# Weights kept resident, earlier loads between sequences, and a bias moved from TensorE to an eviction, in an attention and expert-FFN layer

### Which function is being tuned?

```python
# attention; x: 2048 tokens x 1024
q = (x @ Wq + bq).reshape(..., 8, 128) + pe;  kv = x @ Wkv + bkv;  k = k + pe
probs = softmax(causal(q @ k.T / sqrt(128)))
x = layernorm(x + (probs @ v) @ Wo)
# FFN; groups of 32 tokens, es = 128 expert-sets of hidden size 32
logits = einsum('bntd,des->bntes', grouped, Wc) + bc + tie
perm = (logits == max(logits, axis=tokens of the group))
permuted = einsum('bntd,bntes->bnesd', grouped, perm)
inner = relu(einsum('bnesd,esdf->bnesf', permuted, W1) + b1)
result_permuted = einsum('bnesf,esdf->bnesd', inner, W2) + b2
x = layernorm(x + einsum('bnesd,bntes->bntd', result_permuted, perm))
```

### Which lines change?

- w_q gets a place of its own and is loaded once, ahead of the first sequence; w_kv moves into the region of the x tiles.
- The loads of xT and w_kv of the next sequence wait for the last scatter (and the last relu), no longer for the stores; the first write of x2 waits for these stores.
- The bias b1 is laid out on the host as 128x2048 and added where e1p is first written (pass 0); the 128 bias products of pass 3 go.
- Each w_2t load is cut into four, two for each half of the expert-sets; TensorE waits for the second half at r = 32.
- To make room, the causal mask shrinks from 2048 to 896 columns, read at a shifting offset, and c_tie is loaded in each sequence after w_o.

The diff, with one line of context:

```diff
     dbc = nc.dram_tensor("bc", [128, 1], F32, kind="ExternalInput").ap()
-    db1 = nc.dram_tensor("b1", [1, 128 * 32], F32, kind="ExternalInput").ap()
+    db1 = nc.dram_tensor("b1", [128, 2048], F32, kind="ExternalInput").ap()
     db2 = nc.dram_tensor("b2", [128, 1024], F32, kind="ExternalInput").ap()
...
     dident = nc.dram_tensor("ident", [128, 128], BF16, kind="ExternalInput").ap()
-    dzl = nc.dram_tensor("zl", [128, 4 * 512], BF16, kind="ExternalInput").ap()
+    dzl = nc.dram_tensor("zl", [128, 896], BF16, kind="ExternalInput").ap()
     dy = nc.dram_tensor("y", [NSEQ, T, cfg.D], F32, kind="ExternalOutput").ap()
...
 
-    o = [18 * 1024]
+    o = [17 * 1024]
     def bump(n):
...
     c_ident = at("c_ident", [128, 128], BF16, bump(256))
-    c_zl = at("c_zl", [128, 4 * 512], BF16, bump(4 * 512 * 2))
+    c_zl = at("c_zl", [128, 896], BF16, bump(896 * 2))
     c_bq = at("c_bq", [128, CH], F32, bump(CH * 4))
...
     c_bc = at("c_bc", [128, 1], F32, bump(4))
-    c_b1 = at("c_b1", [1, 128 * 32], BF16, bump(128 * 32 * 2))
+    c_b1 = at("c_b1", [128, 2048], BF16, bump(2048 * 2))
     c_b2 = at("c_b2", [128, 1024], BF16, bump(2048))
-    c_tie = at("c_tie", [1, T], BF16, bump(T * 2))
     c_ones1 = at("c_ones1", [1, 128], BF16, bump(256))
-    c_onesb = at("c_onesb", [1, 64], BF16, bump(128))
     c_eps = at("c_eps", [128, 1], F32, bump(4))
...
 
+    w_q = at("w_q", [128, CH * 1024], BF16, bump(CH * 1024 * 2))
     r1 = bump(NT * 1024 * 4)
     x2 = at("x2", [128, NT * 1024], F32, r1)
-    w_q = at("w_q", [128, CH * 1024], BF16, r1)
-    w_kv = at("w_kv", [128, CH * 256], BF16, r1 + CH * 1024 * 2)
 
...
     x2t_stage = at("x2t", [128, 8 * 512], BF16, r2)
+    c_tie = at("c_tie", [1, T], BF16, r2 + 16384)
     w_o = at("w_o", [128, CH * 1024], BF16, r2)
...
     xtile = [at(f"xtile{i}", [128, 1024], F32, r5 + i * 4096) for i in range(2)]
+    w_kv = at("w_kv", [128, CH * 256], BF16, r5)
     xtile_bf = at("xtile_bf", [128, 4096], BF16, r5)
...
     for dst, src in [(c_pe, dpehi), (c_ident, dident), (c_zl, dzl), (c_bq, dbq),
-                     (c_bk, dbk), (c_bvb, dbvb), (c_bc, dbc), (c_tie, dtie),
+                     (c_bk, dbk), (c_bvb, dbvb), (c_bc, dbc),
                      (c_ones1, dones1)]:
...
     inc("gpsimd", "sGW", 16, lambda e: e.dma_start(out=w_c, in_=dwc))
+    inc("gpsimd", "sGW", 16, lambda e: e.dma_start(out=w_q, in_=dwq))
     ld_all = now("sLD")
...
     inc("vector", "sDVE", 1, lambda e: e.memset(c_negC[:, :], -cfg.CSHIFT))
-    inc("vector", "sDVE", 1, lambda e: e.memset(c_onesb[:, :], 1.0))
     ones_mark = inc("vector", "sDVE", 1, lambda e: e.memset(
...
     prev_relu = None
+    prev_stores = None
 
...
     for s in range(NSEQ):
-        gwait("gpsimd", "R1w")
         gwait("gpsimd", "R2xT")
         wait("gpsimd", now("sGW"))
+        if prev_relu is not None:
+            wait("gpsimd", prev_relu)
+        if s == 0:
+            wait("gpsimd", consts_v)
         mk_xT = inc("gpsimd", "sGW", 16, lambda e, s=s: e.dma_start(
...
             in_=dxT[s].rearrange("(c p) t -> p c t", p=128)))
-        mk_wq = inc("gpsimd", "sGW", 16, lambda e: e.dma_start(out=w_q, in_=dwq))
         mk_wkv = inc("gpsimd", "sGW", 16, lambda e: e.dma_start(out=w_kv, in_=dwkv))
...
         mk_wo = inc("gpsimd", "sGW", 16, lambda e: e.dma_start(out=w_o, in_=dwo))
+        mk_tie = inc("gpsimd", "sGW", 16, lambda e: e.dma_start(out=c_tie, in_=dtie))
 
...
                         pT[ping][:, :], pT[ping][:, :],
-                        c_zl[:, j * 512: j * 512 + 512], ALU.mult))
+                        c_zl[:, (3 - j) * 128: (3 - j) * 128 + 512], ALU.mult))
                     mask_m[kc] = mv
...
             av = epi["av"]
-            wait("tensor", mk_wo)
+            wait("tensor", mk_tie)
             wait("tensor", av)
...
                 xs = XTS[tt % 2]
-                if qb == 0 and t4 == 0 and prev_relu is not None:
-                    wait("sync", prev_relu)
+                if qb == 0 and t4 == 0:
+                    wait("sync", p1_done)
                 gwait("sync", ("xt", tt % 2))
...
                 wait("vector", wv); wait("vector", xv)
+                if qb == 0 and t4 == 0 and s > 0:
+                    wait("vector", prev_stores)
                 rv2 = inc("vector", "sDVE", 1, lambda e, tt=tt: e.tensor_tensor(
...
         gw1 = {0: inc("gpsimd", W1S[0], 16, lambda e: e.dma_start(out=w_1[0], in_=dw1[0]))}
-        gw2 = {0: inc("gpsimd", W2S[0], 16, lambda e: e.dma_start(out=w_2t[0], in_=dw2[0]))}
+        def w2t_load(q4, part):
+            c0 = 0 if part == 0 else 2048
+            sem = "sW20" if part == 0 else "sW21"
+            inc("gpsimd", sem, 16, lambda e, q4=q4, c0=c0: e.dma_start(
+                out=w_2t[0][:, c0: c0 + 2048], in_=dw2[q4][:, c0: c0 + 2048]))
+            return inc("gpsimd", sem, 16, lambda e, q4=q4, c0=c0: e.dma_start(
+                out=w_2t[0][:, 4096 + c0: 4096 + c0 + 2048],
+                in_=dw2[q4][:, 4096 + c0: 4096 + c0 + 2048]))
+        gw2 = {0: w2t_load(0, 0)}
+        gw2b = {0: w2t_load(0, 1)}
         wait("scalar", ln1)
+        wait("tensor", mk_tie)
         for tb in range(NQB):
...
                         for cc in range(2):
-                            first = (qq == 0 and b == 0 and cc == 0)
-                            stop = (cc == 1) and (q4 < 3)
                             e1v = inc("tensor", "sPE", 1, lambda e, ps=ps, b=b, qq=qq, es=es,
-                                      cc=cc, q4=q4, first=first, stop=stop: e.matmul(
+                                      cc=cc, q4=q4: e.matmul(
                                 ps[b * 32: b * 32 + 32, qq * 64: qq * 64 + 64],
...
                                         [[gq.ap[0][0], 128], [128, 64]]),
-                                start=(cc == 0), stop=stop,
-                                tile_position=(0, 32 * b), skip_group_check=True))
-                        if q4 == 3:
-                            e1v = inc("tensor", "sPE", 1, lambda e, ps=ps, b=b, qq=qq, es=es: e.matmul(
-                                ps[b * 32: b * 32 + 32, qq * 64: qq * 64 + 64],
-                                c_b1[:, es * 32: es * 32 + 32], c_onesb,
-                                start=False, stop=True,
+                                start=(cc == 0), stop=(cc == 1),
                                 tile_position=(0, 32 * b), skip_group_check=True))
...
                 if q4 == 0:
-                    m = inc("vector", "sDVE", 1, lambda e, r=r, ps=ps: e.tensor_copy(
-                        e1p[:, r * 512: r * 512 + 512], ps[:, :]))
+                    m = inc("vector", "sDVE", 1, lambda e, r=r, ps=ps: e.scalar_tensor_tensor(
+                        e1p[:, r * 512: r * 512 + 512], ps[:, :], 0.0,
+                        c_b1[:, r * 512: r * 512 + 512], ALU.add, ALU.add))
                 else:
...
                 gwait("tensor", bkeys4[bidx])
+                if r == 32:
+                    wait("tensor", gw2b[q4])
                 e2v = None
...
                 wait("gpsimd", now("sPE"))
-                gw2[q4 + 1] = inc("gpsimd", W2S[(q4 + 1) % 2], 16,
-                                  lambda e, q=q4 + 1: e.dma_start(out=w_2t[0], in_=dw2[q]))
+                gw2[q4 + 1] = w2t_load(q4 + 1, 0)
+                gw2b[q4 + 1] = w2t_load(q4 + 1, 1)
             rsq_all[q4] = rsq_marks
...
             st_marks.append(stm)
-        gset("R1w", st_marks[-1])
+        prev_stores = st_marks[-1]
         gset("R2xT", sc_last)
...
     ident = np.eye(128, dtype=BF)
-    zl = np.zeros((128, 4, 512), dtype=BF)
     k = np.arange(128)[:, None]
-    qc = np.arange(512)[None, :]
-    for j in range(4):
-        zl[:, j, :] = (qc >= k + 128 * j).astype(BF)
+    c = np.arange(896)[None, :]
+    zl = (c >= k + 384).astype(BF)
     ones1 = np.ones((1, 128), dtype=BF)
     return dict(pehi=pehi, pelo=pelo, tie=tie, ident=ident,
-                zl=zl.reshape(128, 2048), ones1=ones1)
+                zl=zl, ones1=ones1)
 
...
     bc = W["bc"].reshape(128, 1).astype(np.float32)
-    b1 = W["b1"].reshape(1, 128 * 32).astype(np.float32)
+    b1f = W["b1"].reshape(128, 32).astype(np.float32)
+    b1 = np.zeros((128, 2048), dtype=np.float32)
+    for es in range(128):
+        b = es % 4; q = es // 4
+        b1[b * 32:(b + 1) * 32, q * 64:(q + 1) * 64] = b1f[es][:, None]
     b2 = W["b2"].reshape(128, 1024).astype(np.float32)
```

### What did one profiled run look like?

How to read it: one execution, slowest core, us unless ns; L and a number is a source line. 1 busy time by engine, 2 the same in 40 slices (tenths; PEclk the granted TensorE clock), 3 DMA queues, 4 the chain that set the end, 5 groups by cost and what they waited for, 6 DMA issues and landing times.

```text
span 5440.0 us, 65368 instructions; the slowest of 8 cores (5423.5 to 5440.0 us)
## 1 busy us (share of the span) xinstructions
PE 2743.0 (50%) x20121; PEld 1472.5 (27%) x20304; DVE 1451.4 (27%) x3690; ACT 1813.3 (33%) x3808; POOL 28.8 (1%) x55
## 2 busy tenths in 40 slices
PE   5666547421566654743156665473315666547330
PEld 2333224210233322421023332342102333234110
DVE  2221143212232214322222212432222221243221
ACT  0455522112045552211204555221120455522112
POOL 0000000000000000000000000000000000000000
PEclk9678755555767875555576877565557778765555
DMA  4100120563410012056440002105644000210554
GB/s 82 32 16 16 28 43 17 101 132 92 90 32 16 16 34 37 17 109 124 106 81 26 16 16 41 30 17 112 121 119 78 16 16 16 50 21 17 118 114 124
DMA packets 165016, 311.56 MB, mean 57 GB/s; under 512 B 4547, under 2 KB 135763, under 8 KB 157396
## 3 DMA queue, kind: packets, MB, share of 16 engines
q1 hardware_dynamic: 153876, 204.07, 16.0%
q0 software_dynamic: 10816, 103.30, 11.1%
HBM read 309.98 MB, written 100.66 MB: 75 GB/s over the span
## 4 chain that ended last, share of the span: by engine, by line
PE 42%; DMA 18%; ACT 17%; issue 11%; DVE 10%; SPq 0%; ACTq 0%; DVEq 0%; POOL 0%; POOLq 0%
DMA rp_scratch<-rpn 10%; PE pp_pv L365 7%; ACT pT L341 7%; PE pp_s L586 6%; PE pp_w L440 5%; PE pp_s L333 5%; DMA rpe<-rp_scratch 4%; PE pp_s L280 4%; DMA w_kv<-wkv 3%; PE pp_s L553 2%; ACT x2b L542 2%; ACT pTn L387 2%; DVE pT L349 2%; PE pp_s L638 2%; PE pp_w L684 2%
## 5 line engine op out<-in xcount | busy, mean ns | idle before, releaser
L341 ACT ACTIVATE pT<-pp_s,c_negC 128x512 bf16<-128x512 f32 x1280 | 844.2, 690 | 351.6 <-PE pp_pv L365 223.9
L365 PE MATMUL pp_pv<-vS,pT 128*128 128x129 bf16 x5120 | 617.2, 257 | 425.2 <-DVE pT L349 240.1
L365 PEld LDWEIGHTS pp_pv<-vS,pT 128*128 128x128 bf16 x5120 | 391.9, 112 | 792.9 <-issue 789.4
L333 PE MATMUL pp_s<-qT,kT 128*128 128x512 bf16 x1144 | 532.9, 482 | 2.8 <-issue 2.2
L638 PE MATMUL pp_s<-w_2t,inr 32*64 32x256 bf16 x1024 | 141.0, 402 | 666.1 <-DVE rpn L651 528.0
L349 DVE TENSOR_TENSOR pT<-pT,c_zl 128x512 bf16<-128x512 bf16 x512 | 217.6, 425 | 953.1 <-ACT pT L341 952.6
L280 PE MATMUL pp_s<-xT,w_q 128*128 128x512 bf16 x1001 | 228.7, 390 | 419.5 <-DMA w_kv<-wkv 418.5
L586 PE MATMUL pp_s<-gq,w 128*32 128x64 bf16 x4096 | 367.0, 382 | 16.8 <-ACT gq L564 6.6
L651 ACT CAST rpn<-pp_s 128x256 bf16<-128x256 f32 x256 | 95.3, 372 | 794.0 <-DMA rpe<-rp_scratch 714.1
L440 PE MATMUL pp_w<-w_o,atT 128*128 128x512 bf16 x1008 | 267.6, 425 | 96.3 <-DVE x L446 81.8
L651 DVE CAST rpn<-pp_s 128x256 bf16<-128x256 f32 x256 | 108.8, 425 | 688.8 <-DMA rpe<-rp_scratch 620.5
(11 more groups left out here) (89 smaller groups left out, 3104.7 us busy)
## 6 DMA issues: line engine op xcount, KB each, us to landing
rp_scratch<-rpn SPq DMA_DIRECT2D x32, 2048.0 KB, 18.7
rpe<-rp_scratch SPq DMA_DIRECT2D x32, 2048.0 KB, 14.5
xtile<-x SPq DMA_DIRECT2D x64, 512.0 KB, 3.3
w<-w POOLq DMA_DIRECT2D x16, 2048.0 KB, 15.9
w_2t<-w2t POOLq DMA_DIRECT2D x16, 2048.0 KB, 18.6
y<-x SPq DMA_DIRECT2D x64, 512.0 KB, 5.5
xT<-xT POOLq DMA_DIRECT2D x4, 4096.0 KB, 30.1
w_q<-wq POOLq DMA_DIRECT2D x4, 2048.0 KB, 41.1
```

The lines of the kernel that those rows point to most:

```text
L333: return inc("tensor", "sPE", 1, lambda e, kc=kc, ping=ping, h=h, qb=qb: e.matmul(pp_s[ping][:, :], kT[:, kc * 128: kc * 128 + 128], qT[:, ...
L341: ev = inc("scalar", "sACT", 1, lambda e, ping=ping: e.activation(out=pT[ping][:, :], in_=pp_s[ping][:, :], func=AF.Exp, bias=c_negC, scal ...
L365: ping=ping, sub=sub, kc=kc, kcmax=kcmax: e.matmul(bank[:, colo: colo + 129], pT[ping][:, sub * 128: sub * 128 + 128], vS[:, kc * 132: kc ...
```

### How fast was the old version?

| | |
|---|---|
| time before, median of 2 runs | 5439.14 us (5438.08 to 5440.21) |
| the profiled execution's own time | 5441.55 us |
| its span, slowest core (core 2) | 5440.0 us |
| spans of the 8 cores | 5423.5 to 5440.0 us |
| PE (TensorE) busy | 2743.0 us, 50% |
| DVE (vector engine) busy | 1451.4 us, 27% |
| ACT (scalar engine) busy | 1813.3 us, 33% |
| chain that ended last | PE 42%, DMA 18%, ACT 17%, issue 11%, DVE 10% |
| granted TensorE clock, mean of core 2 | 0.651 |

### What happened to the run time?

Faster: a run takes 7.5% less time than it did.

| | before | after |
|---|---|---|
| time, median | 5438.42 us (10 runs, 5435.95 to 5505.39) | 5035.11 us (11 runs, 5024.1 to 5070.54) |
| ratio, 95% interval | | 0.9253 (0.9222 to 0.9284) |
| span of the profiled execution, slowest core | 5440.0 us (core 2) | 5034.9 us (core 0) |
| PE, DVE, ACT busy | 2743.0, 1451.4, 1813.3 us | 2601.2, 1498.6, 1833.9 us |
| granted TensorE clock, mean of that core | 0.651 | 0.667 |

The account below looks back on a forecast made before the run. Both changed stretches were taken to lie on the path that sets the end, because each sequence follows the last in full: 5439 - 228 (boundaries) - 176 (last passes) + 5 (first sequence) = 5040 us, 8 times in 10 between 4985 and 5110.

Parts of the forecast that it names:

- the second term: Last pass of the first FFN product: evictions no longer wait for bias products, 44 us a sequence, 176 us in all.
- the first write of e1p: Pass 0 of the first FFN product: the bias joins an eviction that exists already, so no cost was counted.
- The boundary between sequences: From last scatter add to next sequence's start: xT loads start early, 76 us saved at each of three boundaries, about 228 us.
- The bias: Last pass of the first FFN product: an eviction every 15.15 us against 3.22 us before; removing bias products saves 176 us.
- The allowance for the clock: Last pass of the first FFN product: 48 us a sequence, less a little for the halved clock, say 44 us.
- The split w_2t load: Second FFN product: brings nothing, since it waits for rpn copies held by the round trip through HBM.
- The first sequence: Start of the kernel: loses about 5 us, since xT now waits for w_q and a larger b1.
- The other side: Rival: xT load crawls beside the vector engine and half clock sets the last pass's pace; about 5450 us, within 2% 0.03.

### Why was the prediction right?

The forecast was 5040 us with a range of 4985 to 5110; 5035.1 us were measured. The outcome has two causes, and each was shown by runs of its own: the loads of the next sequence no longer wait for the norm and the stores of the last one (228 us by the stages of the traces, of 405 us in all), and TensorE no longer alternates between products of 128 rows and of one row of contraction (179 us). The mechanism was right in both. Two smaller steps inside the second term were not, and they stand under the clock and the first write of e1p below.

**The boundary between sequences.** The prediction had the loads start right after the last scatter add, land within 34 us, TensorE fill two banks and then wait for the statistics of the norm: 76 us at each of three boundaries, 228 us. The traces show 228.4 us from the last scatter add to the first exp (the attention's exponential). TensorE had the loads after 33.3 us, the stall for the statistics was 5.7 us, and its idle time fell from 118.1 to 39.0 us. With the one wait for the stores put back and w_q still loaded once, TensorE idled 101.7 us and the kernel took 5218.7 us in place of 5035.1: the early start is nearly the whole gain there. The prediction did not part that from the bytes saved. With w_q read again in each sequence, but early and into its own place, the kernel took 5039.7 us, at most 5 us more at a boundary: what its own place bought is that the loads can start early, and hardly the traffic.

**The bias.** The prediction read from two rows that an eviction of the last pass took 15.15 us against 3.22 us in the pass before, and took 44 us a sequence for it, 176 in all. The stages from the first gather product to the second FFN product gave 178.9 us, and the bias change alone 174.4 us by the same stages and 169 us by its time (5270.8 against 5439.4 us). It would have been wrong to count the bias products by their own busy time, 118.4 us in the kernel. What made them dear was their place: with the same 128 products issued 32 in a row behind the main products the kernel took 5262.7 us, and a third product of the full 128 rows in the same place gave 5289.7 us, against 5439.4 us. So it is the alternation of one-row with 128-row products that costs 15 us an eviction; why it does is open.

The Trainium skill says in TensorEngine Tiling (Array Packing), Key Properties, under Tiling Modes, that a change of the tiling mode, and not just of the tile, drains TensorE. These traces agree with it, if a one-row product counts as another mode: 32 alternating triples took 15.15 us, and the same products grouped 4.4 us. No run here shows the mode itself.

**The allowance for the clock.** The prediction took the pace of 3.22 us from one row of the pass before the last, four evictions 48 us shorter, and struck 4 us off because the granted clock in the old last pass is 0.50, the lower of the two levels. The gain came out at 44.7 us a sequence, so the size was near, but the ground was not, and that is luck. In the new last pass of the second sequence the last two evictions went at a granted clock of 1.00, and their 64 products took 3.50 and 3.79 us; the 64 main products ahead of the grouped ones took the same 3.79 us at 0.50. What the traces show in its place: from its first product to its last, the new last pass takes 14.9 to 15.7 us, like the other passes of the kernel before, which took 13.4 to 15.7 us. The row of 3.22 us came from the fastest of those twelve. The new last pass has adds into e1p of 2.4 to 4.1 us ahead of its last one, where the old one had 0.69 us, and TensorE at times waits for them. Where such adds took 1.28 to 1.82 us, at the same clock of 1.00, 64 products took 2.9 us; which of the two slows the other is open.

**The first write of e1p.** The prediction put the bias there at nothing, since that eviction exists already. It is not free: with the bias it took 2.86 us in the mean, and the plain copy 1.58 us. On the slowest cores pass 0 went from 13.6 to 13.9 us up to 15.6 to 15.8 us, 7.9 us in the kernel, against 181 us that the last passes gave back (242.6 to 61.2 us). On every one of the eight cores the mean of this write is higher than before.

**The split w_2t load.** Forecast: nothing, since the second FFN product waits for copies held by the round trip through HBM. From the second FFN product to the last scatter add: 1306.6 us before, 1305.4 us after. The split did do what it was made for: TensorE's waits for w_2t there fell from 127.3 to 72.1 us. But its waits for the rpn copies grew from 528.0 to 598.9 us, so the time only moved from one wait to the other. No run splits the load alone.

**The first sequence.** Forecast: 5 us lost, since xT now waits for w_q and a larger b1. Measured: 4.5 us up to the first exp; TensorE's wait for its first loads went from 64.0 to 68.3 us.

**The other side.** That the xT load might crawl beside a busy vector engine did not come true: it landed in 29.0 to 29.6 us with the row sums running beside it, 29.8 to 34.5 us before. That the halved clock might set the pace of the last pass anyway is refuted by the grouped products: 4.4 us an eviction at the same granted clock of 0.50.

### What carries over to other kernels?

Look at what the next iteration's loads wait for: two waits may look like one, and here a weight that shared its region with the output held the loads behind the stores, and TensorE idled 118 us at each of three boundaries, 39 us after the change. When a pass with a few small extra products is far slower than its neighbours, compare the pace of the passes, and not the small products' busy time; move a bias to an eviction that is there anyway (and price the longer eviction, 8 us here), or issue products of another contraction height together. Of the latter the run here shows the time alone: its sums did not all hold both the products and the bias, so an order that keeps them has still to be found. Price a load's bytes only where the load is on the path: not reading w_q was worth 16.4 us a boundary behind the stores, and at most 5 us when the loads started early.

### What was not expected of the hardware?

The 32 one-row products behind 64 others took 0.61 us together, 19 ns each, where one between others held TensorE for about 0.16 us and made the pair beside it take 0.32 us.

The first FFN product slows the vector engine and the scalar engine. The vector engine's add of 128x512 took 0.69 us when it ran beside gather products or alternating ones, and 1.28 to 4.18 us beside this product at full pace in the kernel after. The clock does not decide that: with the bias products grouped, an add took 3.01 us at a granted clock of 0.50, the level of the alternating products. The scalar engine's relu, which reads e1p and writes inr in SBUF and touches no PSUM, shows the same: 0.63 us for all 16 of the kernel before, and this in the timeline of the kernel after:

```profile
2161.37 3.03 ACT L621 ACTIVATE inr<-e1p 128x512 bf16<-128x512 f32 x1 [0.72 <-DVE e1p L614]
2165.46 0.63 ACT L621 ACTIVATE inr<-e1p 128x512 bf16<-128x512 f32 x1 [1.06 <-DVE e1p L614]
```

The first of these ran beside 64 products, the second when they had ended. The Trainium skill says in SBUF — State Buffer, SBUF: two separate sides, that TensorE, the scalar engine and the vector engine's own port pair never wait on anyone; this trace does not agree, and the measurement decides: 3.03 us beside the products, 0.63 us without. That the product reads gq with a step of 128 elements is a candidate for the cause; no run here changed the step, and it stays open.
